# Layer norm roots taken to GpSimd, and the queries of three tiles rounded before the keys

**Trace summary.** How to read it: one execution, slowest core, us unless ns; L and a number is a source line. 1 busy time by engine, 2 the same in 40 slices (tenths; PEclk the granted TensorE clock), 3 DMA queues, 4 the chain that set the end, 5 groups by cost and what they waited for, 6 DMA issues and landing times.

```text
span 3587.9 us, 84796 instructions
## 1 busy us (share of the span) xinstructions
PE 3059.0 (85%) x28231; PEld 2594.6 (72%) x28232; DVE 2360.9 (66%) x7621; ACT 2017.1 (56%) x5122; POOL 826.3 (23%) x803
## 2 busy tenths in 40 slices
PE   6798989898989899897788888888888888698994
PEld 5677777777777777775677777777776777588983
DVE  4666666666666666666577777777777777466662
ACT  2455555555555555554666666666666666366663
POOL 1100000000000000001122222222222222277885
PEclk8999999999999999998888899888899889699997
DMA  2110101011010101010011110111011011266667
GB/s 69 47 34 25 34 25 34 26 33 28 30 34 25 34 25 34 25 34 14 25 34 35 28 28 28 28 31 38 28 28 28 28 29 37 67 102 102 101 103 152
DMA packets 138868, 151.43 MB, mean 42 GB/s; under 512 B 19633, under 2 KB 122049, under 8 KB 138472
## 3 DMA queue, kind: packets, MB, share of 16 engines
q1 hardware_dynamic: 96664, 106.97, 11.0%
q0 software_dynamic: 40608, 40.93, 7.3%
q10 hardware_dynamic: 1392, 0.94, 0.1%
HBM read 85.03 MB, written 73.47 MB: 44 GB/s over the span
## 4 chain that ended last, share of the span: by engine, by line
PE 60%; DVE 21%; issue 9%; ACT 8%; SPq 1%; DVEq 1%; POOL 0%; DMA 0%; POOLq 0%; ACTq 0%
PE bank L602 7%; PE bank L1112 7%; DVE row_max L1802 6%; PE bank L822 4%; PE bank L700 3%; PE bank L983 3%; PE bank L883 3%; PE bank L706 3%; PE bank L628 3%; PE bank L849 2%; ACT work_r L1204 2%; PE bank L888 2%; DVE work_r L1930 2%; PE bank L1131 2%; PE bank L825 2%
## 5 line engine op out<-in xcount | busy, mean ns | idle before, releaser
L1222 ACT ACTIVATE work<-bank 99x396 f32<-99x396 f32 x768 | 346.9, 501 | 540.3 <-PE bank L706 539.5
L1802 DVE TENSOR_REDUCE row_max<-bank 99x2 bf16<-99x396 f32 x768 | 401.0, 563 | 112.3 <-PE bank L689 107.3
L1562 POOL TENSOR_TENSOR work_r<-work,work_r 99x384 fp32r<-99x384 f32 x128 | 109.9, 875 | 1460.6 <-ACT work_r L1204 1460.6
L1656 POOL DMA_INDIRECT acc<-work x216 | 337.8, 1564 | 110.5 <-ACT work L1505 56.6
L700 PE MATMUL bank<-work_r 128*99 128x396 f32 x768 | 317.9, 414 | 39.6 <-DVE row_max L1802 29.7
L689 PE MATMUL bank<-work_r 128*99 128x198 f32 x1536 | 262.3, 280 | 88.3 <-DVE row_max L1802 82.3
L849 PE MATMUL bank<-ident_sb,work_r 128*128 128x128 f32 x1188 | 238.2, 372 | 95.8 <-ACT work_r L1319 57.5
L849 PEld LDWEIGHTS bank<-ident_sb,work_r 128*128 128x128 f32 x1188 | 202.6, 198 | 133.4 <-ACT work_r L1319 87.8
L706 PEld LDWEIGHTS bank<-neg_ident,row_max 99*99 99x99 bf16 x3072 | 266.0, 126 | 42.5
L1358 ACT ACTIVATE work<-bank 64x256 f32<-64x256 f32 x594 | 227.3, 383 | 108.2 <-PE bank L900 97.3
L689 PEld LDWEIGHTS bank<-work_r 128*99 128x99 f32 x1536 | 178.2, 166 | 146.0 <-DVE row_max L1802 143.5
(11 more groups left out here) (244 smaller groups left out, 7430.6 us busy)
## 6 DMA issues: line engine op xcount, KB each, us to landing
work<-in_x SPq DMA_DIRECT2D x64, 588.0 KB
work<-slots SPq DMA_DIRECT2D x216, 97.0 KB, 2.1
h_dram<-work SPq DMA_DIRECT2D x64, 148.5 KB
acc<-work SPq DMA_DIRECT2D x198, 48.0 KB
out<-acc SPq DMA_DIRECT2D x4, 2376.0 KB, 20.7
work<-h_dram SPq DMA_DIRECT2D x195, 48.0 KB, 2.2
acc<-work POOLq DMA_INDIRECT x216, 3.6
slots<-work,slot_i POOLq DMA_INDIRECT x198
```

Source lines behind the costliest of these rows:

```text
L1222: act.activation(probs[:, pair_slot(u, p), b, :], bank[4 + b][0:B, 0:2 * SEQ], ACT.Exp)\
L1656: pool.indirect_dma_start(acc[:, :], bass.IndirectOffsetOnAxis(ap=xs[:, r, b, ROW - 1:ROW].bitcast(U32), axis=0), y_x[:, r, b, :], None, c ...
L1802: dve.tensor_reduce(row_max[:, u, b, 2 * p:2 * p + 2], bank[2 + b][0:B, 0:2 * SEQ].rearrange("p (e s) -> p e s", e=2), AX.X, ALU.max).then ...
```

**Old kernel.**

| what | value |
|---|---|
| time, median of 3 runs (lowest to highest) | 3577.43 us (3574.88 to 3578.7) |
| the profiled execution's own time, and its span | 3589.71 us, 3587.9 us |
| busy over the span: TensorE matmul, VectorE, ScalarE, GpSimd | 85%, 66%, 56%, 23% |
| chain of work that ended last, by engine | TensorE 60%, VectorE 21%, issue 9%, ScalarE 8% |

**Reference program.**

```python
h = tokens_of_the_images(x)                           # [64, 198, 192]
# attention among images
n1 = (h - mean(h, -1)) / sqrt(var(h, -1) + 1e-5)
q, k, v = split(n1 @ in_proj_weight.T + in_proj_bias)  # 12 heads of 16
q, k = q / max(norm(q), 1e-12), k / max(norm(k), 1e-12)
attn = softmax((q . k) * exp(min(logit_scale, log(100))))
h = h + (attn @ v * head_scale) @ out_w.T + out_b
# experts
n2 = (h - mean(h, -1)) / sqrt(var(h, -1) + 1e-5)
h = h + two_chosen_experts(n2) + shared_expert(n2)
```

**Change tried.** The eight-step root of the two layer norms of a group is replaced by a power (-0.5) on GpSimd, followed by three VectorE instructions (one Newton round). Each layer norm is cut in two, with other work between its halves: `gate_logits` in one, `place` in the other. In its fixed order GpSimd takes one root ahead of `count`, the other ahead of `dispatch`. The roots of the queries' and keys' lengths stay as they were. ScalarE rounds the queries of the three tiles and then their keys, where it went tile by tile; the waits of VectorE, GpSimd and TensorE are renumbered for that. ScalarE's exponential for the gate comes after the first attention exponentials instead of ahead of them. Some semaphores of the setup are merged.

```diff
             def high_parts(g):
-                for u in range(GT):
-                    act.wait_ge(s_qkn2, g * GT + (u + 1))
-                    for side, rows in enumerate((slice(0, 2), slice(0, 4, 2))):
+                for side, rows in enumerate((slice(0, 2), slice(0, 4, 2))):
+                    for u in range(GT):
+                        act.wait_ge(s_qkn2, g * GT + (u + 1))
                         heads = slice(side * H, side * H + H)
                         src = qkn2[:, u, heads, :][:, :, None, :].broadcast_to([T, H, 2, DH])
                         act.activation(stack2[:, u, heads, rows, :], src, ACT.Copy).then_inc(s_hi2, 1)
...
                     experts_input_t(i)
                     input_high(i)
-                    gate(i)
                 exponentials(i + 1, 0)
                 if not first:
+                    gate(i)
                     shared_up(i, 0)
...
             def low_k(g):
                 for u in range(GT):
-                    pool.wait_ge(s_hi2, g * (2 * GT) + (2 * u + 2))
+                    pool.wait_ge(s_hi2, g * (2 * GT) + (GT + u + 1))
...
+            def row_root_of(g):
+                pool.wait_ge(s_roots_in, row_root(g) + 1)
+                pool.tensor_tensor(rstd2[:, :], veps2[:, :], neg_half[:, 0:1].broadcast_to([T, GT]), ALU.pow).then_inc(s_roots, 1)
...
             for g in range(GROUPS):
+                if g + 2 < GROUPS:
+                    row_root_of(g + 2)
                 count(g)
                 if g + 2 < GROUPS:
                     low_k(g + 2)
+                if g + 1 < GROUPS:
+                    expert_root_of(g + 1)
                 dispatch(g)
...
+            def newton(y, v, w, root):
+                dve.wait_ge(s_roots, root + 1)
+                link(dve.scalar_tensor_tensor(out=w, in0=y, scalar=-0.5, in1=y, op0=ALU.mult, op1=ALU.mult))
+                link(dve.tensor_tensor(w, w, v, ALU.mult))
+                link(dve.scalar_tensor_tensor(out=y, in0=w, scalar=1.5, in1=y, op0=ALU.add, op1=ALU.mult))
...
-                link(dve.tensor_tensor(veps2[:, :], mv2[:, :, 1], veps2[:, :], ALU.add))
-                rsqrt(rstd2[:, :], veps2[:, :], half_y2[:, 0:GT])
+                dve.tensor_tensor(veps2[:, :], mv2[:, :, 1], veps2[:, :], ALU.add).then_inc(s_roots_in, 1)
+
+            def normalized(dst, src, root, done):
+
+                newton(rstd2[:, :], veps2[:, :], half_y2[:, 0:GT], root)
...
             def low_q(g):
                 for u in range(GT):
-                    dve.wait_ge(s_hi2, g * (2 * GT) + (2 * u + 1))
+                    dve.wait_ge(s_hi2, g * (2 * GT) + (u + 1))
...
                     input_low(i)
+                if front:
+                    row_variances(i + 2, par, loads)
+                if not first:
                     gate_logits(i)
                 if front:
-                    rows(i + 2, par, loads)
+                    rows(i + 2, par)
...
                 residual(i + 1, 1 - par, not first)
+                expert_variances(i + 1)
                 if not first:
                     place(i, par)
                 expert_rows(i + 1, 1 - par, landed)
```

More of the change, by code:

```diff
@@ L234, in vit_block @@
         rstd2 = sb("rstd2", [T, GT])
+        neg_half = sb("neg_half", [T, 1])
         half_y2 = sb("half_y2", [T, GT * 2 * H])
@@ L282, in vit_block @@
         s_const2 = sem("s_const2")
-        s_expand = sem("s_expand")
         s_setup2 = sem("s_setup2")
@@ L379, in vit_block @@
         s_stored = sem("s_stored")
-        s_dummy = sem("s_dummy")
+        s_roots_in = sem("s_roots_in")
+        s_roots = sem("s_roots")
         s_iotas = sem("s_iotas")
@@ L407, in vit_block, with row_root, expert_root @@
         s_add = [sem(f"s_add{n}") for n in range(RING)]
+        def row_root(g):
+            return min(g, 1) if g < 2 else 2 * g - 1
+        def expert_root(g):
+            return 2 + 2 * g if g < GROUPS - 1 else 2 * GROUPS - 1
         def up_half(ps, n):
@@ L527, in _ @@
                 sp.dma_start(slots[k][DUMMY:SLOTS, :].rearrange("(r p) c -> p r c", p=T),
-                             pads_sb[:, EXPERTS:PADS, k:k + ROW]).then_inc(s_dummy, 16)
+                             pads_sb[:, EXPERTS:PADS, k:k + ROW]).then_inc(s_pads, 16)
             for i in range((GROUPS - 3) // 2):
@@ L536, in _ @@
             pads_of(sp, 0)
-            sp.wait_ge(s_dummy, 32)
             sp.wait_ge(s_tab, 1)
@@ L540, in _ @@
                 sp.wait_ge(s_scat[n], SCATTERED[n])
-            sp.wait_ge(s_pads, 32 * EXPERTS)
+            sp.wait_ge(s_pads, 32 * EXPERTS + 32)
             def load_rows(k, j, r):
@@ L575, in _ @@
             pe.wait_ge(s_const, CONST_LANDED)
-            pe.wait_ge(s_setup_v, 1)
+            pe.wait_ge(s_setup_v, 2)
             pe.wait_ge(s_setup_p, 4)
@@ L835, in heads_t @@
                     if n == 0:
-                        pe.wait_ge(s_hi2, g * (2 * GT) + (2 * u + 1))
+                        pe.wait_ge(s_hi2, g * (2 * GT) + (u + 1))
                         pe.wait_ge(s_lo2_q, g * GT + (u + 1))
                     if n == 1:
-                        pe.wait_ge(s_hi2, g * (2 * GT) + (2 * u + 2))
+                        pe.wait_ge(s_hi2, g * (2 * GT) + (GT + u + 1))
                         pe.wait_ge(s_lo2_k, g * GT + (u + 1))
@@ L1171, in _ @@
             act.wait_ge(s_const, CONST_LANDED)
-            act.wait_ge(s_setup_v, 1)
+            act.wait_ge(s_setup_v, 2)
             act.wait_ge(s_setup_p, 4)
@@ L1536, in _ @@
                 .then_inc(s_setup_p, 1)
+            pool.memset(neg_half[:, :], -0.5)
             pool.memset(ones_sb[:, :], 1.0).then_inc(s_iotas, 1)
@@ L1549, in _ @@
             pool.wait_ge(s_iotas, 6)
-            pool.wait_ge(s_setup_v, 1)
+            pool.wait_ge(s_setup_v, 2)
             def split_w_up(n):
@@ L1626, in dispatch, with expert_root_of @@
                             payload[:, par, u, k:k + ROW], None).then_inc(s_scat[par], 16)
+            def row_root_of(g):
+                pool.wait_ge(s_roots_in, row_root(g) + 1)
+                pool.tensor_tensor(rstd2[:, :], veps2[:, :], neg_half[:, 0:1].broadcast_to([T, GT]), ALU.pow).then_inc(s_roots, 1)
+            def expert_root_of(g):
+                pool.wait_ge(s_roots_in, expert_root(g) + 1)
+                pool.tensor_tensor(rstd2[:, :], veps2[:, :], neg_half[:, 0:1].broadcast_to([T, GT]), ALU.pow).then_inc(s_roots, 1)
+            row_root_of(0)
             low_k(0)
@@ L1633, in _ @@
             pool.wait_ge(s_pads_made, 2)
+            row_root_of(1)
             low_k(1)
+            expert_root_of(0)
             for g in range(GROUPS):
+                if g + 2 < GROUPS:
+                    row_root_of(g + 2)
                 count(g)
@@ L1671, in _ @@
             dve.tensor_scalar(neg_ident[:, :], ident_sb[:, :], -1.0, None, ALU.mult)
-            dve.tensor_tensor(embed_add[:, :, :], embed_add[:, :, :], pos_sb[:, :, :], ALU.add).then_inc(s_expand, 1)
-            dve.wait_ge(s_expand, 1)
+            dve.tensor_tensor(embed_add[:, :, :], embed_add[:, :, :], pos_sb[:, :, :], ALU.add).then_inc(s_setup_v, 1)
+            dve.wait_ge(s_setup_v, 1)
             dve.wait_ge(s_setup_p, 4)
@@ L1883, in _, with variances @@
             assert base[0] + steps[0] == FIRST_STEPS + 0, steps[0]
-            def layer_norms(dst, src, landed, done):
+            def variances(src, landed):
                 for u in range(GT):
@@ L1901, in layer_norms, with row_variances, rows @@
                                       ALU.subtract, ALU.mult).then_inc(done, 1)
-            def rows(g, par, loads):
-                layer_norms(xn2, h_in[:, par, :, :], (s_h_in[par], loads * 32), s_xn2)
+            def row_variances(g, par, loads):
+                variances(h_in[:, par, :, :], (s_h_in[par], loads * 32))
+            def rows(g, par):
+                normalized(xn2, h_in[:, par, :, :], row_root(g), s_xn2)
             def norms(g, tiles=range(GT)):
@@ L1972, in last_down, with expert_variances @@
                 last.then_inc(s_y, 1)
+            def expert_variances(g):
+                dve.wait_ge(s_h2, g * GT + GT)
+                variances(h2, None)
             def expert_rows(g, par, landed):
-                dve.wait_ge(s_h2, g * GT + GT)
                 if landed is not None:
                     dve.wait_ge(s_scat[par], landed)
-                layer_norms(payload[:, par, :, 1:1 + D], h2, None, s_x3n)
+                normalized(payload[:, par, :, 1:1 + D], h2, expert_root(g), s_x3n)
             def input_low(g):
@@ L2091, in _ @@
             dve.memset(q_bd2[:, :, :, :, :].rearrange("p u h e s -> p (u h e s)").bitcast(F32), 0.0).then_inc(s_setup2, 1)
-            rows(0, 0, 1)
+            row_variances(0, 0, 1)
+            rows(0, 0)
             norms(0)
@@ L2234 @@
 FIRST_STEPS = IMAGES * STEPS_OF_AN_IMAGE
-STEPS_OF_FIRST_GROUP = 58
-STEPS_OF_A_GROUP = 60
+STEPS_OF_FIRST_GROUP = 40
+STEPS_OF_A_GROUP = 48
 def kernel(**inputs):
```

**Outcome.** New time over old: 1.0245, so slower.

The change made the kernel slower. Its median is 3667.35 us against 3578.06 us, 89 us more, a ratio of 1.0245 (95% interval 1.0232 to 1.0257). The profiled execution took 3671.07 us, with a span of 3669.2 us. Nearly all of the difference is in the second stage: from the first scores of its first group to those of its last it took 1318.2 us before and 1398.8 us after, 80.6 of the 81.3 us between the two spans. (The profiled execution before, 3589.71 us, was itself 12 us above that kernel's median.)

A forecast was written before the change was run, and what follows sets the result against it. Each second-stage turn's end was taken as bound by a relay of ScalarE, VectorE, GpSimd and TensorE; roots bring little, reordering 0.55 us over 33 turns, 18 us, giving 3559 us (3543 to 3577 us).

The forecast's parts named there:

- the keys, rounded later, would still be in time: Second stage: GpSimd's 3.79 us of key subtractions begin some 0.9 us later, yet end in time for the third keys' transposes.
- the roots bring little: Layer norms: some 2 us less VectorE work a turn, but TensorE waited only 0.25 us a turn for experts' rows.
- the relay of roundings and evictions on ScalarE: End of each second-stage turn: ScalarE's total stays, nearly full from roundings to last eviction, 0.35 us idle a turn.
- the least gain: Lower bound, 0.35 us a turn: ScalarE's idleness ahead of the query evictions, 6.9 + 2.1 us in 26 turns.
- the sum for the reordering: Second stage, queries rounded first: 0.55 us a turn taken between the bounds, 18 us over 33 turns.
- an upper bound of what the reordering changes: TensorE's waits for VectorE's first two subtractions: 27.2 us in 26 turns, 1.05 us a turn at most to gain.
- the part that was to bring 18 us: Rounding queries before keys in the second stage: 33 turns at 0.55 us, at the bounds 11 and 34 us.
- the 0.35 to 1.05 us a turn that were forecast: Second-stage gain from reordering: ScalarE's idleness ahead of query evictions as lower bound, TensorE's waits for VectorE subtractions as upper.
- The danger named in the prediction, a stretched GpSimd: Later keys and power stretch GpSimd; TensorE waits 0.4 us a turn more than saved, about 3590 us; slower: 0.11.

**Why the prediction was wrong.**

The forecast was 3559 us (3543 to 3577 us), and the kernel took 3667 us.

Some words first. A turn is one pass of the second stage's pipeline, for a group of three tiles. In it TensorE transposes queries and keys, then the experts' normalized rows, and then takes a dense run: the scores, the gate, the second products of the scores and the shared expert's products, with hardly a wait in between. A low turn is one in which TensorE's clock was at its lower level (1.2 and not 2.4 GHz) for over 5 of the 9 us behind the start of the scores.

**The main cause: the change moved TensorE's low clock from the transposes, which have some slack, into the dense run, which has none.** Before, none of the 31 turns counted was low; after, 27 were, and these took 44.35 us against 41.03 us for the other four. With 12 transposes whose result nobody reads put into the wait before the scores, and nothing else of the work altered, 5 turns were low and the changed kernel took 3579.16 us in place of 3667 us. The mean granted clock of the stage hides this: it was 0.90 before and 0.89 after.

**Neither part does it alone.** With the new order of rounding alone the kernel took 3595.47 us; with the roots and the moved exponential alone 3573.45 us. Added, these two differences (1.0039 and 0.9983) would make some 8 us more; together they make 89 us more. The order lets TensorE finish the transposes early. With the old root it then waited 1.9 us for the experts' rows, and the clock stayed up behind the scores in 29 of 31 turns. The quicker root makes the rows ready early too, so TensorE waits 0.5 us there and 1.5 us for ScalarE right before the scores. With the old eight steps put back for that one norm, most of the wait returned to the rows' transposes, 12 turns were low, and the time fell to 3617.16 us. With the gate's exponential put back in its old place it stayed at 3670.82 us, so that part of the change has no share in the loss.

**What the prediction had right.** It said that the keys, rounded later, would still be in time: GpSimd's subtractions ended 0.3 us later, and TensorE's waits name no GpSimd work. It said that the roots bring little: without the order, the rest of the change brings 0.17%. It said that the relay of roundings and evictions on ScalarE is nearly full: the last evictions started just 0.14 us sooner in the turn shown, though that is less than the 0.35 us a turn that it took as the least gain.

**The step that failed** is the sum for the reordering. It took TensorE's waits for VectorE's subtractions, 27.2 us in 26 turns, as an upper bound of what the reordering changes, and with that put the clock of the later matmuls at nothing. The waits went away, but they had not only cost time. They lay in the stretch in which the clock sat at its lower level (0.69 between roundings and scores). Without them the idle time gathered at the end of that stretch, and the clock was low in the next (0.66), where the same matmuls took 10.08 us in place of 6.57 us. So the part that was to bring 18 us lost 15 us alone and 89 us with the quicker root.

A second step failed too, and partly hid behind a number that came out. The stretch from the roundings to the scores did become 0.90 us shorter, within the 0.35 to 1.05 us a turn that were forecast, but not because ScalarE's evictions came sooner. Before, the scores began 1.40 us behind the start of those evictions, after it 0.64 us: TensorE's own transposes, 371 ns each on average against 277 ns after, had come last. With the old order of rounding and the new roots, the one turn that kept the full clock there took 10.06 us, against 10.10 us with the new order. That this gain lay in the forecast range was luck.

The danger named in the prediction, a stretched GpSimd, did not come: the power took 0.86 to 0.89 us twice a turn, and with it and the old order of rounding the kernel was the fastest of all, 3573.45 us.

The Trainium skill, page "TensorE: Matmul & The Clock Gate", section "HAM oscillation — how this bites in real kernels", tells of a kernel whose waits in every tile make TensorE start each tile slow, so that a loss is paid per tile. The trace agrees in that the loss came in 27 of 31 turns; in the turn shown, though, the clock fell 2.7 us behind the start of the dense run and not ahead of it. How often it fell went with where the idle time lay: in 2 of 31 turns with 1.9 us ahead of the rows' transposes, in 12 with 1.5 us there and 0.5 us ahead of the scores, in 27 with 0.5 and 1.5 us. Within one kernel the same waits went with either level, so what decides in a single turn stays open.

**What to carry to other kernels.**

Before a wait of TensorE is counted as a gain, look at the granted clock of each stretch of the turn, and ask which matmuls run at the lower level now, and which may when the wait is gone or has moved. Here the low clock cost 0.8 to 1.0 us in the turns compared, under transposes that partly wait for another engine, and 3.3 us a turn in the dense run. Two changes that are each within half a per cent can together cost 2.5%, so where a change has several parts, time them apart and together. Where TensorE must wait before a dense run, matmuls put into that wait, whose result nobody reads, are a cheap test.

**What was not expected of the hardware.**

The clock of TensorE followed how its idle time was spread, and not only how much there was. After the change and with the new order of rounding alone, the stretch from the roundings to the scores had the same length and busy time (10.10 us, with 5.66 and 5.72 us busy), but the mean granted clock of the stage was 0.89 and 0.96. A higher mean clock did not make a faster kernel either: the profiled execution with the order alone took 3587.05 us at 0.96, and the one without the order 3576.17 us at 0.91.

VectorE's subtraction for the queries took 552 ns when it ran ahead of GpSimd's, and 1054 ns beside it; GpSimd's own went from 1287 to 1076 ns. The Trainium skill, page "SBUF — State Buffer", section "Who interferes with whom", says that a VectorE instruction with two inputs in SBUF contends with a GpSimd instruction that reads SBUF; these numbers agree. Almost nothing of that gain reached ScalarE's last evictions, which started 0.14 us sooner.

A power on GpSimd over 128 x 3 numbers took 0.86 to 0.89 us, where its addition over 128 x 16 numbers (bf16) took 0.22 us.
